# A fused state-space and mixture-of-experts block: the last two chunks run densely through all experts

### What does this kernel compute?

```python
mod = (_silu(c) @ wmod).reshape(32, 6, 1, -1)
sa, ca, ga, sb, cb, gb = (mod[:, i] for i in range(6))     # ga, gb kept at |.| >= 0.25
h = _layernorm(x) * (1 + ca) + sa                          # x: 32 x 256 x 128
x = x + ga * attn(h)
h = _layernorm(x) * (1 + cb) + sb
x = x + gb * ffn(h)
...
def attn(x):                                               # a selective scan over 256 steps
    xc, z = split(x @ in_proj_w.T + in_proj_b)
    xs = silu(conv(xc)[:, :seqlen]); Bm, Cm = xs @ B_w.T + B_b, xs @ C_w.T + C_b
    dt = clip(softplus(xs @ dt_w.T + dt_b), 0.001, 0.2)
    state = clip(state * exp(dt_t * A) + dt_t * B_t * x_t, -10, 10); y = C_t . state
    out = (y * silu(z)) @ out_w.T + out_b + residual
    return ln_g * layernorm(out) + ln_beta
...
def ffn(x):                                                # 8 experts of 128 -> 256 -> 128, 2 of them per token
    probs = softmax(xt @ Wg); topv, topi = top_k(probs, 2); topv = topv / sum(topv)
    moe = sum over the token's two experts of topv * (gelu(xt @ Wu[e]) @ Wd[e])
    return gelu(xt @ W1) @ W2 + moe
```

### What was edited?

The three rounds after the scan are replaced by code of their own. The experts' part of chunks 14 and 15 isn't sorted: each of the nine experts (the shared one first) multiplies all 512 tokens, and VectorE sums the results with a weight per token and expert, zero where the expert wasn't chosen. The eight experts' weights are loaded once into the first quarter of the decays' buffer during the last scan round; first products lie in turn in `up_ps` and in two banks of the scan, second products in the scan's other two. The sorted results of chunk 13 are still gathered, between chunk 15's second-norm operations.

```diff
-ROUNDS = range(-2, CH + 3)
+ROUNDS = range(-2, CH)
+TAIL = ("down3", "turn_y", "proj", "turn2", "logits")
+DENSE = (CH - 2, CH - 1)
+ORDER = [(q, e) for q in DENSE for e in range(EX)]
...
+        w_dense = decay[:, 0:E * (F + FT * D) // (N * BQ), :, :].rearrange("p g n b -> p (g n b)")\
+            .rearrange("p (e f) -> p e f", e=E)
+        pick = counts[:, 0:TAKES * NT, :].rearrange("p (i j) e -> p i j e", i=TAKES)
+        cw = starts[:, 0:NT, :]
...
+        def dense_bank(n, f):
+
+            return up_ps[f][:, :] if n % 2 == 0 else scan_ps[:, 2 + f, :]
...
+                if c == CH - 1:
+                    sp.wait_ge(decay_turned, HALVES * (T * c + SPT))
+                    for e in range(E):
+                        sp.dma_start(w_dense[:, e, :], w_ffn[e + 1]).then_inc(dense_in, 16)
...
+            q = CH - 1
+            pool.wait_ge(yo_stored[0], 32 * (q - 1))
+            pool.wait_ge(yo_stored[1], 32 * (q - 1))
+            pool.wait_ge(final_step, 2 * (q - 2))
+            gather(q - 2, 0)
+
+            pool.wait_ge(x2_step, 3 * q)
+            pool.wait_ge(base_step, 2 * (q - 1) + 1)
+            nc.gpsimd.tensor_tensor(base[:, (q - 1) % 2, :, :], base[:, (q - 1) % 2, :, :], x2[:, :, :],
+                                    ALU.add).then_inc(base_step, 1)
+            inverse_root(mv2[:, :, 1], ve2, rstd2, NT, mv2_done, ve2_done, rstd2_done, q, NT)
...
+            gather(q - 2, 1)
+            pool.wait_ge(weighed, q - 1)
...
+            pool.wait_ge(dense_read, EX)
+            nc.gpsimd.tensor_tensor(xg[:, 0, :, :], xg[:, 0, :, :], gate_b[:, :, :].broadcast_to([P, NT, D]),
+                                    ALU.mult).then_inc(final_step, 1)
...
+            def dense_gelus(n):
+
+                if n == 0:
+                    act.wait_ge(work_full, work_count("down2", CH - 1))
+                elif n == 1:
+                    act.wait_ge(work_full, work_count("down3", CH))
+                else:
+                    act.wait_ge(dense_full, n - 1)
+                for f in range(FT):
+                    act.wait_ge(dense_up[f], n + 1)
+                    nc.scalar.activation(hid[:, n % HBUF, f, :], dense_bank(n, f), ACT.Gelu).then_inc(dense_gelu[f], 1)
+
+            def gap(q):
+
+                act.wait_ge(gap_done, q + 1)
+                nc.scalar.activation(rt[:, 1, :], rt[:, 0, :], ACT.Exp).then_inc(gap_exp, 1)
+
+            act.wait_ge(y_done, T * CH)
+            act.wait_ge(work_full, work_count("turn_y", CH - 1))
+            nc.scalar.activation(y_tok[:, :, :], y_ps[:, :, :], ACT.Copy).then_inc(y_kept, 1)
+            keep_down(3, CH)
+            gap(CH - 2)
+            for n, (q, e) in enumerate(ORDER):
+                if (q, e) == (CH - 1, 0):
+                    full("turn2", CH)
+                    act.wait_ge(dense_up[FT - 1], n)
+                    nc.scalar.activation(h2_t[:, :], work[:, :], ACT.Copy).then_inc(work_read, 1)
+                dense_gelus(n)
+                if (q, e) == (CH - 1, 1):
+                    exp_table()
+                    gap(CH - 1)
...
+            def weights_of(q):
+
+                dve.wait_ge(index_done, NT * (q + 1))
+                nc.vector.tensor_copy(top_f[:, :, :], top_i[:, :, 0:2]).then_inc(route_step, 1)
+                share(q)
+                n = (TAKES + TAKES + 1) * (q - DENSE[0])
+                for i in range(TAKES):
+                    nc.vector.tensor_tensor(pick[:, i, :, :], iota_e[:, :, :].broadcast_to([P, NT, E]),
+                                            top_f[:, :, i:i + 1].broadcast_to([P, NT, E]), ALU.is_equal).then_inc(pick_step, 1)
+                dve.wait_ge(pick_step, n + TAKES)
+                dve.wait_ge(route_step, ROUTE * (q + 1))
+                for i in range(TAKES):
+                    nc.vector.tensor_tensor(pick[:, i, :, :], pick[:, i, :, :],
+                                            shares[:, q % 2, i, :].unsqueeze(2).broadcast_to([P, NT, E]),
+                                            ALU.mult).then_inc(pick_step, 1)
+                dve.wait_ge(pick_step, n + 2 * TAKES)
+                nc.vector.tensor_tensor(cw[:, :, :], pick[:, 0, :, :], pick[:, 1, :, :], ALU.add).then_inc(pick_step, 1)
+
+            def read_dense(n):
+
+                q, e = ORDER[n]
+                bank = scan_ps[:, n % 2, :].rearrange("p (j d) -> p j d", d=D)
+                acc = xg[:, q % 2, :, :]
+                dve.wait_ge(dense_full, n + 1)
+                if e == 0:
+                    dve.wait_ge(stored, MOVES * (q - 1))
+                    nc.vector.tensor_tensor(base[:, q % 2, :, :], bank, gate_b[:, :, :].broadcast_to([P, NT, D]),
+                                            ALU.mult).then_inc(base_step, 1)
+                    dve.wait_ge(base_step, 2 * q + 1)
+                    nc.vector.sem_inc(dense_read, 1)
+                elif e == 1:
+                    dve.wait_ge(pick_step, (TAKES + TAKES + 1) * (q - DENSE[0] + 1))
+                    nc.vector.tensor_tensor(acc, bank, cw[:, :, 0:1].broadcast_to([P, NT, D]), ALU.mult)\
+                      .then_inc(dense_read, 1)
+                else:
+                    dve.wait_ge(dense_read, n)
+                    for j in range(NT):
+                        last = nc.vector.scalar_tensor_tensor(out=acc[:, j, :], in0=bank[:, j, :],
+                                                              scalar=cw[:, j, e - 1:e], in1=acc[:, j, :],
+                                                              op0=ALU.mult, op1=ALU.add)
+                    last.then_inc(dense_read, 1)
...
+            top(q - 1)
+            full("turn_y", CH)
+            for j in range(NT):
+                tokens = slice(j * P, (j + 1) * P)
+                last = nc.vector.tensor_tensor(
+                    yz[:, tokens].rearrange("p (s g b) -> p s g b", g=COLS, b=BQ),
+                    work[:, tokens].rearrange("p (g s b) -> p s g b", g=COLS, b=BQ),
+                    z_act[:, q % 2, tokens].rearrange("p (s g b) -> p s g b", g=COLS, b=BQ), ALU.mult)
+            last.then_inc(work_read, 1)
+            weights_of(q - 1)
+            read_dense(0)
+            full("proj", CH)
+            dve.wait_ge(h_res_done, q + 1)
+            dve.wait_ge(x2_step, 3 * q)
+            nc.vector.tensor_tensor(o[:, :, :].rearrange("p j d -> p (j d)"), work[:, :],
+                                    h_res[:, q % 2, :], ALU.add).then_inc(work_read, 1)
+            dve.wait_ge(work_read, work_count("proj", CH))
+            moments(o, bn2, mv2, NT, mv2_done)
+            dve.wait_ge(rstd2_done, q + 1)
+            normalise(o, o, mv2, rstd2, NT, on_done)
+            read_dense(1)
+            read_dense(2)
+            dve.wait_ge(x2_step, 3 * (q + 1))
+            moments(x2, bn3, mv3, NT, mv3_done)
+            read_dense(3)
+            dve.wait_ge(rstd3_done, q + 1)
+            dve.wait_ge(work_full, work_count("turn2", CH - 1))
+            dve.wait_ge(scattered, GATHERS * (q - 1))
+            normalise(h2, x2, mv3, rstd3, NT, n2_done)
+            for e in (4, 5, 6):
+                read_dense(e)
+            weigh_first(q - 2)
+            read_dense(7)
+            weigh_second(q - 2)
+            read_dense(8)
+            top(q)
+            weights_of(q)
+            for e in range(EX):
+                read_dense(EX + e)
+            dve.wait_ge(dense_read, 2 * EX)
+            nc.vector.tensor_tensor(xg[:, q % 2, :, :], xg[:, q % 2, :, :], gate_b[:, :, :].broadcast_to([P, NT, D]),
+                                    ALU.mult).then_inc(last_step, 1)
+            dve.wait_ge(last_step, 1)
+            dve.wait_ge(base_step, 2 * (q + 1))
+            nc.vector.tensor_tensor(base[:, q % 2, :, :], base[:, q % 2, :, :], xg[:, q % 2, :, :],
+                                    ALU.add).then_inc(last_step, 1)
...
+            def dense_products(n):
+
+                q, e = ORDER[n]
+                if n == 0:
+                    for f in range(FT):
+                        pe.wait_ge(gelu_done[f], up_place(3, CH - 1) + 1)
+                if n == 1:
+                    pe.wait_ge(state_done, HALVES * T * CH)
+                    pe.wait_ge(dense_in, 16 * E)
+                if e == 0:
+                    pe.wait_ge(work_read, work_count("turn2", q + 1))
+                w = w_shared if e == 0 else w_dense[:, e - 1, :]
+                for f in range(FT):
+                    if n >= 2:
+                        pe.wait_ge(dense_gelu[f], n - 1)
+                    nc.tensor.matmul(dense_bank(n, f), w[:, f * P:(f + 1) * P], h2_t[:, :],
+                                     start=True, stop=True).then_inc(dense_up[f], 1)
+
+            def dense_down(n):
+
+                q, e = ORDER[n]
+                w = w_shared if e == 0 else w_dense[:, e - 1, :]
+                if n < 2:
+                    pe.wait_ge(state_done, HALVES * T * CH)
+                else:
+                    pe.wait_ge(dense_read, n - 1)
+                for f in range(FT):
```

(102 more changed lines are left out.)

### What did one profiled run look like?

How to read it: one execution, slowest core, us unless ns; L and a number is a source line. 1 busy time by engine, 2 the same in 40 slices (tenths; PEclk the granted TensorE clock), 3 DMA queues, 4 the chain that set the end, 5 groups by cost and what they waited for, 6 DMA issues and landing times.

```text
span 1323.4 us, 36709 instructions
## 1 busy us (share of the span) xinstructions
PE 1138.0 (86%) x13860; PEld 907.9 (69%) x13860; DVE 1011.3 (76%) x2503; ACT 830.7 (63%) x1661; POOL 818.3 (62%) x749
## 2 busy tenths in 40 slices
PE   1399889999999998999999898999999999994642
PEld 0176666877777777777687777777786877784542
DVE  4177889798989888888889798888888887873300
ACT  1674836776767677676767676776777776542421
POOL 1643456476777768585766677685867575435443
PEclk9998999999999999999999999999999999996976
DMA  4000003343342424343433425143444343435452
GB/s 120 17 2 10 2 18 113 105 129 106 106 144 72 148 62 154 90 129 114 136 114 117 117 82 157 51 148 90 133 116 129 105 129 103 127 109 152 124 174 60
DMA packets 148128, 136.08 MB, mean 103 GB/s; under 512 B 15088, under 2 KB 110832, under 8 KB 147952
## 3 DMA queue, kind: packets, MB, share of 16 engines
q1 hardware_dynamic: 138464, 116.27, 29.4%
q0 software_dynamic: 8192, 16.79, 4.2%
q10 hardware_dynamic: 1296, 0.68, 0.2%
HBM read 102.23 MB, written 31.46 MB: 101 GB/s over the span
## 4 chain that ended last, share of the span: by engine, by line
PE 64%; DVE 16%; issue 7%; ACT 6%; POOL 4%; DMA 2%; SPq 0%; DVEq 0%; POOLq 0%; ACTq 0%
PE scan_ps L1185 16%; PE scan_ps L1205 12%; PE up_ps L1335 9%; PE work L1292 9%; PE y_ps L1224 7%; PE work L1231 5%; DVE state L906 5%; DVE h L870 3%; DVE scan_ps L897 2%; ACT L679 2%; ACT decay L668 2%; POOL slots_in L542 1%; PE work L1253 1%; PE work L1260 1%; PE work L1282 1%
## 5 line engine op out<-in xcount | busy, mean ns | idle before, releaser
L668 ACT ACTIVATE decay<-dt,neg_a 128x256 f32<-128x256 f32 x1024 | 425.1, 497 | 1.1 <-DVE dt L936 0.5
L906 DVE TENSOR_SCALAR state<-scan_ps 128x512 f32<-128x512 f32 x512 | 329.2, 684 | 76.8 <-PE scan_ps L1205 73.4
L897 DVE TENSOR_TENSOR scan_ps<-scan_ps,state 128x512 f32<-128x512 f32 x512 | 332.2, 694 | 59.1 <-PE scan_ps L1185 55.5
L1185 PE MATMUL scan_ps<-ident,decay 128*128 128x128 f32 x2048 | 298.2, 283 | 32.6 <-DVE state L906 27.3
L1185 PEld LDWEIGHTS scan_ps<-ident,decay 128*128 128x128 f32 x2048 | 226.0, 143 | 90.3 <-DVE state L906 66.8
L1205 PE MATMUL scan_ps<-dtx_tok,b_rows 32*128 32x128 f32 x4096 | 219.6, 297 | 8.2 <-DVE scan_ps L897 7.9
L1205 PEld LDWEIGHTS scan_ps<-dtx_tok,b_rows 32*128 32x128 f32 x4096 | 167.9, 186 | 81.3 <-DVE scan_ps L897 58.9
L542 POOL DMA_INDIRECT slots_in<-h,place x128 | 127.2, 994 | 94.1 <-issue 48.2
L1335 PE MATMUL up_ps<-xg_t,w_batch 128*128 128x128 f32 x1024 | 134.7, 287 | 41.0 <-ACT hid L679 36.3
L1224 PE MATMUL y_ps<-state,c_diag 128*32 128x128 f32 x4096 | 165.8, 280 | 0.0
L555 POOL DMA_INDIRECT yg<-slots_out,place x128 | 122.0, 953 | 67.4 <-issue 42.1
(11 more groups left out here) (147 smaller groups left out, 1426.2 us busy)
## 6 DMA issues: line engine op xcount, KB each, us to landing
w_batch<-in_w_ffn SPq DMA_DIRECT2D x256, 256.0 KB
xg<-slots_in SPq DMA_DIRECT2D x64, 256.0 KB
slots_out<-yo SPq DMA_DIRECT2D x64, 256.0 KB, 3.5
x_in<-in_x SPq DMA_DIRECT2D x64, 64.0 KB, 2.3
x_res<-in_x SPq DMA_DIRECT2D x64, 64.0 KB, 3.6
out_y<-base SPq DMA_DIRECT2D x64, 64.0 KB, 1.8
slots_in<-xg SPq DMA_DIRECT2D x4, 512.0 KB, 5.8
slots_in<-h,place POOLq DMA_INDIRECT x128
```

The costliest lines, as they stand in the source:

```text
L668: nc.scalar.activation(decay[:, groups, n, :], dt[:, q % 2, tokens].rearrange("p (g b) -> p g b", b=BQ), ACT.Exp, scale=neg_a[:, n:n + 1]) ...
L897: nc.vector.tensor_tensor(half_of(i), half_of(i), rows_of_state(k + 1, i), ALU.mult).then_inc(decayed, 1)
L906: nc.vector.tensor_scalar(rows_of_state(k, i), half_of(i), -CLIP, CLIP, ALU.max, ALU.min).then_inc(state_done, 1)
L1185: last = nc.tensor.matmul(scan_ps[:, g // 2, g % 2 * D:(g % 2 + 1) * D], decay[:, at // BQ, :, :].rearrange("p n b -> p (n b)"), ident[:, ...
```

### How fast was the old version?

| | us |
|---|---|
| median of 3 (lowest to highest) | 1324.71 (1320.43 to 1325.65) |
| profiled execution, its span | 1325.64, 1323.4 |
| TensorE busy in the span | 1138.0 (86%) |
| VectorE, ScalarE, GpSimd busy | 1011.3, 830.7, 818.3 |

### Faster or slower?

The kernel now needs 4.3% less time.

The changed kernel takes 1268.14 us (1265.46 to 1268.73) against 1325.0 us before, a ratio of 0.9574 with a 95% interval of 0.9549 to 0.9599: 57 us less. The profiled span is 1266.5 us.

What follows compares the result with a forecast made beforehand. TensorE was to bound the end: 1191.5 us plus 2 (down product), 66 (passes), 4, 2, 3 and 4 (small terms) gave a span of 1272.5; with 2 more, 1274 us, 8 in 10 between 1266 and 1285.

Steps and rivals of the forecast that it cites:

- TensorE would bound the dense passes: Eighteen passes after the scan: TensorE sets the pace at 3.67 us each; GELUs (2 x 0.60) and VectorE's sum (1.13) stay under it.
- A pass at 3.67 us: One expert over 512 tokens: two products of 512 columns, 1.88 us, plus a down product, 1.79 us; eighteen are 66 us.
- The small terms: After the scan: 4 us turns, projection, logits; 2 table loads, first GELU; 3 last sum, gate, add; 4 store and end.
- a start 1.2 us too early: The sum starts from the scan's last read-out at 1191.5 us, plus 2 for the last batch's down product.
- Chunk 15's norms hidden behind chunk 14's passes: After the scan: chunk 15's way to its second norm, estimated at 25 us, is covered by chunk 14's nine passes, 33 us.
- the feared case: VectorE, behind GpSimd's gathers, holds the banks: eighteen passes take 132 us, time about 1340 us; slower overall was given 0.02.
- The 2 MB of dense weights landing late: Before the dense passes: a smaller possible miss, weights arriving late, worth some 4 us.
- The clock near 1: After the scan: with TensorE busy the granted clock stays near 1; at half the clock, passes would take 7.3 us each.

### Why was the prediction right, and which of its terms missed?

**The main cause.** What the change takes away is the DMA route of the two last chunks, which little work covered after the scan. With scatter, reads of expert numbers, weights, fetch and gather left out of the two chunks in the kernel before, it took 1285.88 us, 36.6 less than its own comparison of 1322.46; the whole change gave 57. The traces divide the time, in us, from the start of the down product of chunk 13's last batch to the end of the program:

| | before | before, without the DMA route | changed |
|---|---|---|---|
| in all | 131.4 | 94.7 | 73.9 |
| TensorE busy | 60.8 | 55.2 | 67.8 |
| TensorE idle up to its last product | 46.8 | 24.0 | 0.0 |
| behind the last product | 23.8 | 15.5 | 6.1 |
| of that, the sync engine's wait for the last engine to end | 0.2 | 6.1 | 0.2 |

The route's 36.7 us in this table are 22.8 of waits, 8.3 at the end and 5.6 by which the same products were shorter at a higher clock (0.79 granted up to the last product before, 0.91 without the route). The 6.1 us of the last row are a closing operation of GpSimd, which lasted 10.53 us there and 4.00 us before and ended after everything else; they aren't work of the batches. Less that, the route itself is worth 42 to 43 us, as an estimate. The rest of the 57 us, 14 to 15 us by the same reckoning, is read from the traces alone and no run isolates it: 24 us of waits between the batches' products are gone (10.9 of them for GELUs) and 3.5 us of copy, store and sum at the end, against 12.6 us of added work on TensorE. What the order adds, chunk 14's passes before chunk 15's norms, wasn't isolated either; with chunk 15 alone run densely, and chunk 14 and chunk 15's norms left as before, the kernel still gained 32 us.

**TensorE would bound the dense passes: right.** Its busy time is 30.00 of 30 us in two windows after the scan, and leaving out two of eighteen passes shortened the stretch by 7.0 us, 3.50 us each.

**A pass at 3.67 us: the mis-sized term, 3.50.** A pass is one expert over 512 tokens: two first products of 512 columns and a down product. The two first products were put at 1.88 us, the span of four records in the timeline. The last record of the four shows 0.59 us, and the next product already starts under it, so a group's span is longer than the time it takes from TensorE. In the chain the two products occupy 1.72 us, four times 0.43. Eighteen passes are 63.0 and not 66 us, half of the 6 us between the forecast span of 1272.5 and the measured 1266.5. The Trainium skill ("FP8 and Floating Point Precision", TensorE Precision Notes) counts four passes through the array for a true FP32 matmul, and "TensorE: Matmul & The Clock Gate" of the Trainium skill, Part 1 (Wait — 56ns, not 53.3ns?), has a warm 512-column matmul start every 215.7 ns. An estimate from these two pages, 0.86 us for a product of 512 columns, agrees with the trace, 1.72 us for two. The forecast of 1274 us stood 6 us above the measured 1268.14, and most of its misses had the same sign, so no large error was hidden by another.

**The small terms: 4.3 us too many together, and a start 1.2 us too early.** Turns (transposes), projection and logits were put at 4 us and took 2.56 (0.44, 0.89, 0.44 and 0.79). Two us were set aside for table loads and the first GELU; TensorE never saw them, since the 1.28 us load of 1195.59 ran under the next product and turn. The last sum, gate and add took 2.6 us and not 3, the store and end 3.5 and not 4. Against that, the forecast counted from the beginning of the scan's last read-out and not from its end, 0.57 us later, and the scan of this run ended 0.6 us later too.

**Chunk 15's norms hidden behind chunk 14's passes: right.** They were put at 25 us. The transpose of the scan's output, where that way starts, stands at 1196.4 us and GpSimd's last operation for the second norm ends at 1218.1, 22 us; TensorE asks for it at 1225.7. The gathers of chunk 13, interposed in GpSimd's program, fit as well. So the feared case, VectorE held up by GpSimd and the passes with it, didn't come: there were 7.6 us to spare.

**The 2 MB of dense weights landing late, a risk put at 4 us: did not happen.** They were issued from 1181.10 to 1185.8 us, a median of 4.2 us from landing, and first needed at 1196.8.

**The clock near 1: right, and a smaller part than it looked.** The granted clock was 0.98 from 1190 us to the end, against 0.76. Useless products in the two long waits of the kernel before kept it at 1.00 there and brought it to 1318.28 us, 5.4 us less; an estimate of all that the lower clock cost there, from the products that ran longer (3.79 against 2.02 us and the like), is 11 us. The rows show two levels, 0.50 and 1.00. The Trainium skill ("TensorE: Matmul & The Clock Gate", Part 1, What's actually happening) names two, 1.2 and 2.4 GHz, and the ratio agrees.

**A single hop removed would have misled.** Leaving out scatters and gathers alone gave 17 us and not the 34 expected: behind the scatter stood the sync engine's reads of expert numbers and weight issues, 6.6 us long, and at the end GpSimd's closing operation held the program for 6.1 us. Leaving out those reads and weights alone showed no difference (ratio 0.9987, 0.9966 to 1.0008). Each branch hides the other; with both and the fetch left out the gain was 36.6 us.

### What carries over to other kernels?

A sorted, gathered or otherwise latency-rich path whose hops other work covers in the steady state (TensorE is busy 71.28 of 75 us in 1000:1075) can be wrong for the last tiles of a pipeline, where little covers them: there 1.8 times the passes at full rate (eighteen against ten batches) were 57 us shorter. No run here shows whether the dense form would cost more in the steady state. Price the dense form by the pitch of its records in the chain, and not by the span of a group, and check that the slower engines' work per pass stays under it. Before removing one hop, ask which other branch ends just before it. When a kernel with something left out is compared, look at what ends its program: here a closing operation hid 6 us of the gain.

### What was not expected of the hardware?

Without the scatter, the sync engine spent from 1199.63 to 1206.21 us on eight reads of expert numbers (pieces of 0.26 to 0.28 us, one read every 0.55 us) and four weight issues (pieces of 0.33 to 0.37 us) ahead of one fetch: its program order was a path of its own, 6.6 us beside the 11.2 us from the first scatter's start to the last one's landing. TensorE's clock fell to 0.50 not only in waits of 11 us: with the route removed a product still took 3.50 us (clock 0.53, behind a wait of 2.69 us) and another 3.78 us (clock 0.50, behind one of 0.69 us), while the dense passes with no gap held 1.00 for 65 us. GpSimd's DRAIN at the end of the program took 4.00 us in the kernel before, whose last gather was issued 5.8 us ahead of it, and 10.53 us in the kernels without scatters and gathers, where it was the last thing to end. It took as long in the changed kernel, but from 1236.0 us on, under the passes, where it cost nothing. Why it takes one or the other stays open.
